# Attention and mixture of experts in one kernel: the ranks copied out by ScalarE, the pair weights made by GpSimd, other slots for batch 6, another buffer for the last normalized rows

## What was changed

ScalarE copies the three rank columns from PSUM to a tile `ranks` in SBUF in the slot of `RANK`, and VectorE reads that tile; the bank counts as free from ScalarE's copy on. The seven small VectorE operations that make the pair weights and write them and the token number into the rows are done by six on GpSimd (`pair_weights`), the reciprocal as a power of -1. Scatters have a table of their own: their offsets go from 77..80 to 80..83, with `SCATTER_SOONER` taken off. For batch 6 the split goes from 6 to 4 slots sooner, the transposes from 10 to 1, the choice from 6 to 2. The normalized rows of the last batch go to `x_res` and not over `x1`, and ScalarE no longer waits for the store of `x1` there.

```diff
-SPLIT_SOONER = (0, 0, 0, 0, 0, 4, 6, 6)
+SPLIT_SOONER = (0, 0, 0, 0, 0, 4, 4, 6)
-WEIGHT, RANK, PLACE, SCATTER = (73, 74), 74, (75, 76), (77, 78, 79, 80)
-ROWT_SOONER, CHOICE_SOONER, PLACE_SOONER = (0, 0, 0, 0, 0, 7, 10, 9), (0, 0, 0, 0, 0, 6, 6, 6), (0, 0, 0, 0, 0, 7, 0, 5)
+WEIGHT, RANK, PLACE, SCATTER = (73, 74), 74, (75, 76), (80, 81, 82, 83)
+SCATTER_SOONER = (0, 0, 0, 0, 2, 10, 3, 8)
+ROWT_SOONER, CHOICE_SOONER, PLACE_SOONER = (0, 0, 0, 0, 0, 7, 1, 9), (0, 0, 0, 0, 0, 6, 2, 6), (0, 0, 0, 0, 0, 7, 0, 5)
...
-                     ... ("rank", 4, RANK, s_rank_read, 1, 1),
+                     ... ("rank", 4, RANK, s_rank_out, 1, 1),
...
# ScalarE, first in its slot
+                if (b := batch_at(g, RANK, sooner=PLACE_SOONER)) is not None:
+                    act.wait_ge(s_rank_mm, b + 1)
+                    if b > 0:
+                        act.wait_ge(s_rank_read, b)
+                    A(ranks[:, :], bank_of("rank", b)[:, 0:3 * E], ACT.Copy).then_inc(s_rank_out, 1)
...
                         act.wait_ge(s_rstd2, b + 1)
-                        act.wait_ge(s_x1_out, 16 * (b + 1))
-                        A(xn2[:, j, :], x1[:, j, :], ACT.Identity, bias=shift2[:, j:j + 1],
+                        if b < B - 1:
+                            act.wait_ge(s_x1_out, 16 * (b + 1))
+                        A(xn2_of(b)[:, j, :], x1[:, j, :], ACT.Identity, bias=shift2[:, j:j + 1],
...
# VectorE: the blocks of WEIGHT[0] and WEIGHT[1] (7 operations) are gone; PLACE[0] reads ranks
-                    dve.wait_ge(s_rank_mm, b + 1)
+                    dve.wait_ge(s_rank_out, b + 1)
...
# GpSimd
+            def pair_weights(b):
+                rows = rows_b[b % 2]
+                pool.wait_ge(s_exp_gap, b + 1)
+                pool.wait_ge(s_both_hot, b + 1)
+                pool.wait_ge(s_euler, 2)
+                if b > 1:
+                    pool.wait_ge(s_scattered, 64 * (b - 1))
+                else:
+                    pool.wait_ge(s_rows_zero, 2)
+                G.tensor_scalar(den[:, :], eg[:, :], 1.0, None, ALU.add).then_inc(s_weight_steps, 1)
+                G.tensor_copy(rows[:, :, R_ID].bitcast(i32), tok[:, b * JT:(b + 1) * JT]).then_inc(s_weight_steps, 1)
+                pool.wait_ge(s_weight_steps, 5 * b + 2)
+                G.tensor_tensor(wt[:, :, 0], den[:, :], minus_one[:, :], ALU.pow).then_inc(s_weight_steps, 1)
+                pool.wait_ge(s_weight_steps, 5 * b + 3)
+                G.tensor_tensor(wt[:, :, 1], wt[:, :, 0], eg[:, :], ALU.mult).then_inc(s_pair_weight, 1)
+                pool.wait_ge(s_pair_weight, b + 1)
+                G.tensor_tensor(hw[:, :, :, :], hot[:, :, :, :],
+                                wt[:, :, :].unsqueeze(3).broadcast_to([P, JT, 2, E]), ALU.mult).then_inc(s_weight_steps, 1)
+                pool.wait_ge(s_weight_steps, 5 * b + 4)
+                G.tensor_tensor(rows[:, :, R_W:R_W + E], hw[:, :, 0, :], hw[:, :, 1, :], ALU.add).then_inc(s_weight_steps, 1)
...
-                    if (b := batch_at(g, SCATTER[k], sooner=PLACE_SOONER)) is not None:
+                    if (b := batch_at(g, SCATTER[k], sooner=SCATTER_SOONER)) is not None:
                         if k == 0:
                             pool.wait_ge(s_pair_rows, b + 1)
-                            pool.wait_ge(s_route_steps, ROUTE * (b + 1))
+                            pool.wait_ge(s_weight_steps, 5 * (b + 1))
                             pool.wait_ge(s_row_parts, b + 1)
```

More of the change, by code:

```diff
@@ L54 @@
 TABLE_A, TABLE_B = [H * (BEFORE - 1) + PLACE[1] + 1 + i for i in range(4)], [H * (B - 1) + PLACE[1] - PLACE_SOONER[-1] + 1 + i for i in range(4)]
-PR, VR, XB, ROUTE = 8, 4, 6, 11
+PR, VR, XB, ROUTE = 8, 4, 6, 6
 CHUNKS = [(e, c) for e in range(PRE) for c in range(NCH)]
@@ L129, in cross_attention_moe @@
         x1 = sb("x_attended", [P, JT, C])
-        xn2 = x1
         qk32 = sb("q_or_k", [P, KC, N])
@@ L172, in cross_attention_moe @@
         hw = sb("hot_weight", [P, JT, 2, E])
+        ranks = sb("ranks", [P, 3 * E])
         pos8 = sb("rank_row", [P, JT, E])
@@ L189, in cross_attention_moe @@
         euler = sb("euler", [P, JT])
+        minus_one = sb("minus_one", [P, JT])
         gelu_ready = sb("gelu_ready", [P, 1])
@@ L223, in cross_attention_moe @@
             semaphore(n) for n in ("pad_out", "pad_zero", "pair_rows", "pair_weight", "pos_f", "pv_mm"))
-        s_q_back, s_q_mm, s_q_out, s_q_read, s_q_split, s_rank_mm = (
-            semaphore(n) for n in ("q_back", "q_mm", "q_out", "q_read", "q_split", "rank_mm"))
+        s_q_back, s_q_mm, s_q_out, s_q_read, s_q_split, s_rank_mm, s_rank_out, s_weight_steps = (
+            semaphore(n) for n in ("q_back", "q_mm", "q_out", "q_read", "q_split", "rank_mm", "rank_out", "weight_steps"))
         s_rank_read, s_res_ready, s_rooted, s_rooted2, s_route_steps, s_router_split = (
@@ L244, in cross_attention_moe, with xn2_of @@
         s_max_row_in = [semaphore(f"max_row_in{i}") for i in range(2)]
+        def xn2_of(b):
+            return x1 if b < B - 1 else x_res
         def head_at(g, lag):
@@ L281, in cross_attention_moe @@
                      ("maxT0", 6, MAXT[0], s_maxT_read, 2, 1), ("maxT1", 6, MAXT[1], s_maxT_read, 2, 2), ("oT", 6, OT, s_oT_read, 1, 1),
-                     ("rowT", 6, ROWT, s_rowT_read, 1, 1), ("logit", 6, LOGIT, s_logit_read, 1, 1), ("rank", 4, RANK, s_rank_read, 1, 1),
+                     ("rowT", 6, ROWT, s_rowT_read, 1, 1), ("logit", 6, LOGIT, s_logit_read, 1, 1), ("rank", 4, RANK, s_rank_out, 1, 1),
                      ("values0", 4, PV[0], s_o_read, 4, 1), ("values1", 5, PV[1], s_o_read, 4, 2),
@@ L842, in _ @@
             V.memset(euler[:, :], math.e).then_inc(s_euler, 1)
+            V.memset(minus_one[:, :], -1.0).then_inc(s_euler, 1)
             V.memset(tdone[:, :], 0.0).then_inc(s_table_const, 1)
@@ L1008, in slot @@
                     dve.wait_ge(s_route_steps, ROUTE * b + 2)
+                    if b > 0:
+                        dve.wait_ge(s_weight_steps, 5 * b)
                     V.tensor_copy(topf[:, :, :], topi[:, :, 0:2]).then_inc(s_route_steps, 1)
@@ L1017, in slot @@
                     V.tensor_tensor(both[:, :, :], hot[:, :, 0, :], hot[:, :, 1, :], ALU.add).then_inc(s_both_hot, 1)
[L1018 to L1034, removed]
@@ L1035, in slot @@
                 if (b := batch_at(g, PLACE[0], sooner=PLACE_SOONER)) is not None:
-                    dve.wait_ge(s_rank_mm, b + 1)
+                    dve.wait_ge(s_rank_out, b + 1)
                     if b > 0:
                         dve.wait_ge(s_rank_read, b)
-                    ps = bank_of("rank", b)[:, 0:3 * E]
-                    V.tensor_tensor(pos8[:, :, :], ps[:, 0:JT * E].rearrange("p (j e) -> p j e", j=JT),
+                    V.tensor_tensor(pos8[:, :, :], ranks[:, 0:JT * E].rearrange("p (j e) -> p j e", j=JT),
@@ L1041, in slot @@
                                     base[:, :].unsqueeze(1).broadcast_to([P, JT, E]), ALU.add).then_inc(s_route_steps, 1)
-                    dve.wait_ge(s_route_steps, ROUTE * b + 10)
-                    V.tensor_tensor(base[:, :], ps[:, JT * E:(JT + 1) * E], base[:, :], ALU.add).then_inc(s_rank_read, 1)
+                    dve.wait_ge(s_route_steps, ROUTE * b + 5)
+                    V.tensor_tensor(base[:, :], ranks[:, JT * E:(JT + 1) * E], base[:, :], ALU.add).then_inc(s_rank_read, 1)
                 if (b := batch_at(g, PLACE[1], sooner=PLACE_SOONER)) is not None:
@@ L1046, in slot @@
                                     pos8[:, :, :].unsqueeze(2).broadcast_to([P, JT, 2, E]), ALU.mult).then_inc(s_route_steps, 1)
-                    dve.wait_ge(s_route_steps, ROUTE * b + 11)
+                    dve.wait_ge(s_route_steps, ROUTE * b + 6)
                     V.tensor_reduce(posf[:, :], hp[:, :, :, :].rearrange("p j k e -> p (j k) e"), X,
@@ L1200, in slot @@
                     pool.wait_ge(s_gap, b + 1)
-                    pool.wait_ge(s_euler, 1)
+                    pool.wait_ge(s_euler, 2)
                     pool.wait_ge(s_pair_weight, b)
                     G.tensor_tensor(eg[:, :], euler[:, :], gap[:, :], ALU.pow).then_inc(s_exp_gap, 1)
+                if (b := batch_at(g, WEIGHT[1], sooner=CHOICE_SOONER)) is not None:
+                    pair_weights(b)
                 if (b := batch_at(g, ROOT2)) is not None:
@@ L1213, in slot @@
                         pool.wait_ge(s_rows_zero, 2)
-                    G.tensor_copy(rows16[:, :, 0:C], xn2[:, :, :]).then_inc(s_row_high, 1)
+                    G.tensor_copy(rows16[:, :, 0:C], xn2_of(b)[:, :, :]).then_inc(s_row_high, 1)
                     pool.wait_ge(s_row_high, b + 1)
-                    G.tensor_tensor(rows16[:, :, C:2 * C], xn2[:, :, :], rows16[:, :, 0:C], ALU.subtract).then_inc(s_row_parts, 1)
+                    G.tensor_tensor(rows16[:, :, C:2 * C], xn2_of(b)[:, :, :], rows16[:, :, 0:C], ALU.subtract).then_inc(s_row_parts, 1)
                 for k in range(2 * JT):
```

(4 more changed lines are left out.)

## What the kernel has to compute

```python
x = x + attention(layernorm(x), ctx, ctx)          # 16 heads of 16, 256 keys, weights Wq Wk Wv Wo
n = layernorm(x)
logits = einsum('bsh,eh->bse', n, Wr)
top_v, top_i = top_k(softmax(logits), 2)
top_v = top_v / sum(top_v)                          # the pair weights
for e in range(8):
    w_e = sum(where(top_i == e, top_v, 0.0), -1)
    h = gelu(einsum('bsh,mh->bsm', n, W1[e]) + b1[e])   # 1024 hidden
    out += (einsum('bsm,hm->bsh', h, W2[e]) + b2[e]) * w_e
return x + out
```

## Baseline

| what | value |
|---|---|
| median of 3 runs | 493.3 us |
| the profiled execution | 495.82 us, its span 494.1 us |
| TensorE (PE) busy | 434.4 us, 88% of the span |
| VectorE (DVE) busy | 348.5 us, 71% |
| ScalarE (ACT) busy | 270.8 us, 55% |
| GpSimd (POOL) busy | 178.6 us, 36% |
| chain that ended last | PE 62%, DVE 14%, DMA 8%, issue 7% |

### One profiled run, no edit

How to read it: one execution, slowest core, us unless ns; L and a number is a source line. 1 busy time by engine, 2 the same in 40 slices (tenths; PEclk the granted TensorE clock), 3 DMA queues, 4 the chain that set the end, 5 groups by cost and what they waited for, 6 DMA issues and landing times.

```text
span 494.1 us, 14015 instructions
## 1 busy us (share of the span) xinstructions
PE 434.4 (88%) x4668; PEld 323.8 (66%) x4668; DVE 348.5 (71%) x821; ACT 270.8 (55%) x664; POOL 178.6 (36%) x183
## 2 busy tenths in 40 slices
PE   7487899999797979798499599999999999999990
PEld 5343445555453544344388499899999999999990
DVE  2247988899698596826706588887778777776760
ACT  4224988989495756565343544445544554455440
POOL 4442321715371625241632237532322232223222
PEclk9767999999797988759779899999999999999996
DMA  6757777797666243343531133443332323232221
GB/s 209 199 159 192 241 222 213 237 246 203 204 176 181 79 128 132 97 120 99 183 93 12 34 53 89 114 111 58 56 57 47 58 46 56 47 58 46 38 31 21
DMA packets 49268, 57.37 MB, mean 116 GB/s; under 512 B 4912, under 2 KB 43952, under 8 KB 49072
## 3 DMA queue, kind: packets, MB, share of 16 engines
q1 hardware_dynamic: 42048, 46.91, 32.8%
q0 software_dynamic: 7152, 9.57, 11.6%
HBM read 37.06 MB, written 19.34 MB: 114 GB/s over the span
## 4 chain that ended last, share of the span: by engine, by line
PE 62%; DVE 14%; DMA 8%; issue 7%; ACT 3%; SPq 2%; POOL 1%; DVEq 1%; POOLq 0%; ACTq 0%
PE bank L511 7%; PE banks L468 6%; PE banks L654 5%; PE banks L655 5%; PE bank L493 5%; PE banks L656 5%; PE bank L681 5%; PE bank L682 5%; PE bank L683 5%; PE bank L521 4%; DMA out_x<-wqkv,area 4%; DVE maxima L942 3%; DVE expert_weights L990 3%; PE bank L638 1%; PE banks L480 1%
## 5 line engine op out<-in xcount | busy, mean ns | idle before, releaser
L1232 POOL DMA_INDIRECT out_x<-wqkv,area x39 | 62.1, 1591 | 134.6 <-DVE wqkv L1093 106.6
L942 DVE TENSOR_REDUCE maxima<-banks 128x2 f32<-128x512 f32 x128 | 85.7, 685 | 35.4 <-PE banks L468 34.7
L727 ACT ACTIVATE area<-banks 128x512 f32<-128x512 f32 x128 | 76.1, 598 | 50.9 <-PE banks L480 50.1
L681 PE MATMUL bank<-expert_weights,area 128*128 x312 | 85.6, 274 | 5.9 <-DVE area L1073 5.9
L821 ACT ACTIVATE area<-banks,bias 128x128 f32<-128x128 f32 x312 | 85.4, 383 | 6.7 <-issue 1.9
L683 PE MATMUL bank<-expert_weights,area 128*128 x312 | 85.6, 274 | 0.0
L682 PE MATMUL bank<-expert_weights,area 128*128 x312 | 85.6, 274 | 0.0
L810 ACT ACTIVATE wqkv<-bank 128x512 f16<-128x512 f16 x39 | 23.3, 598 | 103.5 <-PE bank L638 103.5
L1071 DVE TENSOR_SCALAR area<-area 128x512 f16<-128x512 f32 x78 | 36.0, 462 | 48.5 <-ACT area L821 48.5
L1223 POOL DMA_INDIRECT routed_rows<-rows,pair_row x32 | 35.1, 1096 | 63.4 <-DVE pair_row L1053 56.7
L468 PE MATMUL banks<-area,expert_weights 48*128 48x256 f16 x256 | 51.3, 295 | 7.1 <-DVE maxima L942 7.1
(11 more groups left out here) (156 smaller groups left out, 899.1 us busy)
## 6 DMA issues: line engine op xcount, KB each, us to landing
weights_in<-in_w SPq DMA_DIRECT2D x32, 512.0 KB, 4.4
area<-routed_rows SPq DMA_DIRECT2D x39, 136.0 KB
area<-k_parts SPq DMA_DIRECT2D x16, 192.0 KB, 4.0
expert_weights<-q_parts SPq DMA_DIRECT2D x16, 192.0 KB, 4.2
x_in<-in_x SPq DMA_DIRECT2D x8, 256.0 KB, 3.4
area<-in_ctxT SPq DMA_DIRECT2D x8, 256.0 KB, 4.5
k_parts<-area SPq DMA_DIRECT2D x8, 256.0 KB, 4.0
q_parts<-area SPq DMA_DIRECT2D x8, 256.0 KB, 2.2
```

What stands on the lines that cost most here:

```text
L681: mm(ps, hl[:, p, m, :], w_hi, start=m == 0, stop=False)
L727: A(Pe[:, h % PR, :, :], T_b[h % 2], ACT.Exp, scale=float(D) ** -0.5).then_inc(s_exp_done, 1)
L942: V.tensor_reduce(mx[:, :].rearrange("p (i s h j) -> p i s h j", i=2, s=2, j=JT)[:, h // 8, h % 2, h % 8 // 2, :], S_b[h % 2], X, ALU.max) ...
```

## A guess before measuring

TensorE was taken as busiest in attention, stopped by VectorE's hold on bank 4, and as bounding the tiles. Gains of 7 + 3 + 5 = 15 us, less 1 for new waits, gave 479.3 us, range 472 to 487.

## Timing with the edit

New time over old: 0.9691, so faster.

The changed kernel takes 481.71 us, the median of 4 runs (476.46 to 485.84), against 493.82 us (491.82 to 496.55, 4 runs) of the kernel before beside it: 12.1 us less. Its runs are 476.5 and 477.8 us at a mean granted clock of 0.942, and 485.7 and 485.8 us at 0.921 to 0.925. Ratios, here 0.9691 with a 95% interval of 0.9615 to 0.9766, are taken over the fast runs alone (none over 1.5% above the fastest of its kernel), so they differ from the quotients of the medians. The intervals reach 3 to 5 us to either side. The profile is of the run of 477.8 us, so its span is 18.1 us shorter than that before, more than the medians differ.

A forecast was written before the change was run, and what follows sets the result against it.

The forecast's parts named there:

- Nearly all of the wait for the ranks goes: Attention: ScalarE frees bank 4, so nearly all of TensorE's 11.8 us wait goes, part returning as row-maxima waits; 7 us.
- VectorE loses seven small operations a batch: Attention: fewer small operations help VectorE stay level with the scores; no separate size, counted within the 7 us.
- Batch 6's transposes wait for nothing nine slots later: Change from attention to tiles: the transposes' 4.8 us hold of TensorE goes; only 3 us counted, for batch 4's later scatter.
- The store's chain goes: Last x1 store: ScalarE's 6.8 us and TensorE's 5.3 us stops go with another buffer; 5 us, perhaps 1 more from clock.
- GpSimd's new work is off the path: Work moved to GpSimd stands off the path, as that engine is 36% busy; no time counted.
- the prediction's strongest counter-case: GpSimd falls behind, holding VectorE's x1 addition some 3 us in six batches; 18 us lost, 496 us; given little weight.

## Review

### Why the prediction was right in its sum, and where its steps were not

The forecast was 479.3 us (472 to 487), faster; measured were 481.7 us, 12.1 less than before.

**The main cause is the bank that held the ranks.** Before, the value products waited 11.8 us in five stops for VectorE, in order and behind, to read the ranks out of a PSUM bank that they needed, and TensorE's clock stood at half for 37 us between 60 us and the end of attention, against 10 after. With ScalarE's copy alone put into the kernel before, it took 486.5 us against 494.4, 7.9 less, and its last exponential started at 224.5 us where the whole change has 224.4 and the kernel before 234.2. Taken out of the changed kernel again, it put that point back to 234.6 us. The second cause is the store of the last x1: with the last normalized rows in another buffer alone the kernel took 487.4 us, 6.9 less. The two sum to 14.8 us against 12.1 between the medians of the whole change and 18.1 between the two profiles; every one of these times is uncertain by several us, and the other two parts added nothing that the runs could show on top.

- *Nearly all of the wait for the ranks goes, and some of it comes back as waits for the row maxima; 7 us.* The sign and the size hold (7.9 us measured alone), but not the account of them. Waits for the maxima grew from 2.9 to 11.6 us, and all waits of TensorE in attention fell only from 16.2 to 14.2 us: most of the waiting came back in other places, not a small part. What attention gained, 9.8 us by its last exponential, was for the most part the granted clock, which the prediction left out of this part. Four of the five stops, those of 2.1 to 2.9 us, were followed by stretches at 0.50 to 0.55, 1.2 GHz, one of them from 205 to about 220 us, in which TensorE did 23 to 41 matmuls in 5 us where it does some 45 at full clock. With the copy by ScalarE the stops for the maxima were at most 1.8 us, and the time at half clock from 60 us on was 10 to 14 us in the four kernels that have the copy, against 31 to 38 us in the four that don't. That the clock fell because of the longer stops is read from these traces; no run changed the stops' length alone. The Trainium skill, in TensorE: Matmul & The Clock Gate, section "HAM oscillation — how this bites in real kernels", describes such a fall for waits of some 3 to 5 us for loads: TensorE is put back to half clock by the gap, and the next work starts cold. This trace agrees in the order of events, with stops of 2.1 to 2.9 us and a bank in place of the load.
- *VectorE loses seven small operations a batch, which helps it stay level.* This step failed. They are six, 1.0 us together. The waits for the maxima were 11.1 us with the ranks' copy alone and 11.6 with the whole change, and with the weights put back on VectorE the kernel took 481.6 us against 481.7. VectorE falls behind in bursts: before the stop that ended at 156 us the addition of x1, the statistics and a weight split of 1.2 us came together, 2.6 us in all, and the small operations lay ahead of them, spread among the row maxima.
- *Batch 6's transposes wait for nothing nine slots later; 3 us.* This step failed too. Their wait of 4.8 us went, but they waited 1.2 us in the new place, between the tiles. The first tile came 2.9 us nearer to the end of attention (13.0 us against 15.9 with the old slots), but TensorE then stood 3.4 us for that tile's rows and ran it at a granted clock of 0.65 instead of 0.95. With the old slots put back the kernel took 476.9 us, its span 475.7 against 476.0. The step took for time a wait behind which another one stood.
- *The store's chain goes; 5 us and perhaps 1 for the clock.* Right, and somewhat small: 6.9 us measured alone. TensorE's stop of 5.3 us ended at 278 us, and the stretches from 275 to 280 and from 280 to 285 us stood at 0.82 and 0.83; with the other buffer they stood at 1.00, and ScalarE's wait of 6.8 us moved nowhere.
- *GpSimd's new work is off the path.* Right in the sum, not in each place. In the changed kernel VectorE waited once, 1.7 us, for the residual that GpSimd made late, and with the weights on GpSimd alone the same wait of 2.1 us lay ahead of a stop of 4.7 us on TensorE. The 18 us that the prediction's strongest counter-case set for such holds were far off.

So the sum came close in part by luck: the copy and the buffer gave 2.8 us more than their terms of 7 and 5, the moved slots gave none of their 3 that the runs show, and the 7 of the copy came out mainly by the clock and not by waits that went.

What stays open: why the weights on GpSimd alone had a median of 490.1 us (485.9 to 497.4), 4.3 under the kernel before, while in the changed kernel they are worth nothing that the runs show; and what spreads the runs of the changed kernel over 9.4 us, when with batch 6's old slots four runs lay between 475.9 and 478.8 us. It is not shown that the moved slots gain anything, and they may cost.

### What to carry to other kernels

Let a PSUM bank be emptied by the engine that keeps pace with TensorE, not by the one that is behind, even if the copy is an extra operation: eight copies of 0.19 us bought 7.9 us. Price a stop of TensorE with the granted clock of the stretches behind it: here 16.2 us of waits with stops of up to 2.9 us went with 37 us at half clock, and 14.2 us of waits with stops of up to 1.8 us with 10. Another remedy was not tried: reading the ranks on VectorE ahead of the addition, the statistics and the weight split. Before moving work away from a wait, look which wait would end last without it, and at what clock TensorE will run when that one ends.

### What the runs showed of the hardware that was not expected

- After a stop of 2.9 us on TensorE that ended at 204 us in the kernel before, the granted clock stood at 0.50 from 205 to 220 us, although TensorE was busy for 4.65, 5.00 and 5.00 us of each 5. After the stops of the same length that ended at 129 and 156 us it was back at 1.00 from 135 and 165 us on. A stop of 1.2 us that ended at 231.6 us left it at 1.00.
- Stops of nearly the same length did not always have the same sequel. In the changed kernel the clock stayed at 1.00 after one of 1.65 us that ended at 155.5 us, and fell to 0.70 and 0.61 between 180 and 190 us after one of 1.58 us that ended at 180.2 us. What made the difference is not shown.
- A small operation on GpSimd stretched beside VectorE's weight split. The product of the one-hot rows with the weights, 128x32, takes 0.24 us as a rule, but 1.30 us at 153.30 us in the changed kernel, while VectorE's split ran from 153.29 to 154.50 us:

```profile
153.30 1.30 POOL L1169 TENSOR_TENSOR hot_weight<-one_hot,pair_weight 128x32 f32<-128x32 f32 x1
```

```profile
153.29 1.21 DVE L1003 SCALAR_TENSOR_TENSOR expert_weights<-weights_in,expert_weights 128x1024 f16<-128x1024 f32 x1
```

  The Trainium skill, GPSIMD Engine Reference, section "1. Specifications", says that GpSimd shares its SBUF interfaces with VectorE and contends with instructions there that have two SBUF inputs. The split is one, and this trace agrees: 1.30 us beside it against 0.24.
